# Two attention loops pipelined one tile deeper, with the output and last normalisations made group by group inside attention 1

**Profiler page.** How to read it: one execution, slowest core, us unless ns; L and a number is a source line. 1 busy time by engine, 2 the same in 40 slices (tenths; PEclk the granted TensorE clock), 3 DMA queues, 4 the chain that set the end, 5 groups by cost and what they waited for, 6 DMA issues and landing times.

```text
span 578.5 us, 10124 instructions
## 1 busy us (share of the span) xinstructions
PE 474.0 (82%) x3829; PEld 366.7 (63%) x3829; DVE 291.9 (50%) x827; ACT 186.5 (32%) x355; POOL 154.5 (27%) x181
## 2 busy tenths in 40 slices
PE   2668899888736999999999999995898878850697
PEld 1434556555426888889999999994465655530376
DVE  4526566666444766243233323356557775539501
ACT  1343344443422444411112112130345553330341
POOL 8713011011013001082332144765011000307300
PEclk9789899999855999999999999998559997755599
DMA  8668663510000001101010102004324351000001
GB/s 245 173 182 270 143 161 80 142 30 14 2 2 0 1 1 37 37 1 37 1 37 0 36 24 52 0 1 109 91 60 118 67 140 27 1 1 0 1 19 54
DMA packets 37292, 34.69 MB, mean 60 GB/s; under 512 B 18176, under 2 KB 29056, under 8 KB 37248
## 3 DMA queue, kind: packets, MB, share of 16 engines
q1 hardware_dynamic: 35136, 33.05, 21.6%
q10 hardware_dynamic: 2112, 1.05, 0.6%
HBM read 20.85 MB, written 13.24 MB: 59 GB/s over the span
## 4 chain that ended last, share of the span: by engine, by line
PE 70%; DVE 15%; issue 7%; POOL 5%; ACT 3%; DVEq 0%; ACTq 0%; POOLq 0%
PE bank L1223 19%; PE bank L1128 7%; PE bank L1076 5%; PE bank L1217 5%; PE bank L1219 5%; PE bank L1218 5%; DVE negmax L773 3%; PE bank L1094 3%; PE bank L1107 3%; PE bank L1100 3%; PE bank L1319 3%; PE bank L1328 2%; PE bank L1075 2%; DVE xs L710 2%; PE bank L1154 2%
## 5 line engine op out<-in xcount | busy, mean ns | idle before, releaser
L1223 PEld LDWEIGHTS bank<-w2b,hid 128*128 128x128 f32 x1024 | 119.8, 192 | 2.7 <-issue 0.5
L1223 PE MATMUL bank<-w2b,hid 128*128 128x128 f32 x1024 | 121.0, 276 | 0.0
L773 DVE TENSOR_REDUCE negmax<-bank 128x4 fp32r<-128x480 f32 x128 | 83.0, 653 | 46.5 <-PE bank L1076 46.3
L553 ACT ACTIVATE pT<-bank 120x512 f32<-120x512 f32 x128 | 69.5, 600 | 31.4 <-PE bank L1100 18.1
L1076 PE MATMUL bank<-kd,qs 128*128 128x480 f32 x128 | 71.0, 564 | 3.4 <-issue 2.1
L627 ACT ACTIVATE hid<-bank 128x512 f32<-128x512 f32 x48 | 28.7, 599 | 112.7 <-PE bank L1219 110.9
L397 POOL COPY vb<-vals 120x128 f32<-120x128 f32 x32 | 9.4, 299 | 183.8 <-PE bank L1128 176.2
L1217 PE MATMUL bank<-xh,w1h 128*128 128x512 f32 x128 | 54.4, 425 | 1.5 <-DVE hid L930 1.5
L1219 PE MATMUL bank<-xh,w1l 128*128 128x512 f32 x128 | 51.2, 400 | 0.0
L1218 PE MATMUL bank<-xl,w1h 128*128 128x512 f32 x128 | 50.9, 398 | 0.0
L471 POOL TENSOR_TENSOR x_all<-x_all,ytmp 128x512 f32<-128x512 f32 x24 | 30.9, 1291 | 73.0 <-DVE ytmp L936 67.1
(11 more groups left out here) (174 smaller groups left out, 714.8 us busy)
## 6 DMA issues: line engine op xcount, KB each, us to landing
qs<-qx SPq DMA_DIRECT2D x32, 192.0 KB
kd<-kx SPq DMA_DIRECT2D x128, 45.0 KB
qx<-qh SPq DMA_DIRECT2D x16, 256.0 KB, 3.2
kx<-hid SPq DMA_DIRECT2D x3, 720.0 KB, 6.7
qx<-ql SPq DMA_DIRECT2D x8, 256.0 KB, 4.4
w1b<-in_w SPq DMA_DIRECT2D x8, 256.0 KB, 2.7
w2b<-in_w SPq DMA_DIRECT2D x8, 256.0 KB, 3.2
kx<-yo_all SPq DMA_DIRECT2D x2, 960.0 KB, 8.9
```

The source lines that it names most:

```text
L553: nc.scalar.activation(pT[0:S2, j, :, :], ST[j][0:S2, :].rearrange("k (g q) -> k g q", g=G), ACT.Exp, scale=SCALE).then_inc(a["probs"], 1)
L773: V.tensor_reduce(negmax[:, g, :, MAXROW], SQ[(5 * b + g) % 2][:, 0:J * S2].rearrange("p (j k) -> p j k", j=J), X, ALU.max, negate=True).t ...
L1223: last = T.matmul(bank[s % 2][:, b * D:(b + 1) * D], hid[s % 2][:, k, b * P:(b + 1) * P], w2b[s // TG][:, k, :], start=(k == 0), stop=(k = ...
```

**Timings so far.**

| what | value |
|---|---|
| measured, median of 3 runs | 578.78 us (573.85 to 582.28) |
| profiled execution | 580.26 us, span 578.5 us |
| mean granted clock of TensorE | 0.882 |
| busy: TensorE, VectorE, ScalarE, GpSimd | 474.0, 291.9, 186.5, 154.5 us |
| one tile of attention 1, from one fourth maximum to the next (448.22 to 453.69) | 5.47 us |
| one tile of attention 0, the same point (107.38 to 114.06) | 6.68 us |
| in that tile of attention 1, last score block to max_rows (447.13 to 448.92) | 1.79 us |
| statistics of the last tile of attention 1 end, first transposes of the last FFN begin | 517.87, 541.47 us |
| busy of TensorE in 525 to 540 us | 1.11 of 15 us, granted clock 0.50 |
| one small VectorE operation in the chains of the roots (128x16) | 0.18 to 0.20 us |

**Reference program.**

```python
def ln(x): return (x - mean(x)) / sqrt(var(x) + 1e-5)
x = x + mha(ln(x), ctx, mask) @ Wo.T + bo                  # attention 0, masked softmax
x = x + moe(ln(x))                                         # 8 experts, top 2, capacity 640, relu
x = x + ln(attn(ln(x), ctx) @ Wout.T) * g_out + b_out      # attention 1, softmax without a mask
x = x + gelu(ln(x) @ w1 + b1) @ w2 + b2                    # last FFN, 128 -> 512 -> 128
```

**Modification.** Both attention loops run one iteration more, and pv, the exponentials and the output of a tile move one iteration later against its scores: iteration i has max_rows and scoresT of tile i, the scores of tile i+1, pv of tile i-1 in two halves and the output projection of tile i-2. The turned-back result goes to the upper half of bank 1; groups of queries three and four use bank 0.

In attention 1 the first three groups of four tiles are normalised, multiplied by the gain, added to x and normalised again within the loop. GpSimd makes the root and two Newton steps of each in 19 small linked operations (`pooled_rstd`) with the power operation, ScalarE applies scale and shift, GpSimd multiplies and adds, VectorE takes the statistics of x. The first two groups are also turned within the loop. The last group is made after the loop, on VectorE, with its two powers on GpSimd, while TensorE runs the last FFN on the first groups. The diff below is cut; semaphores and helpers that only rename are left out.

```diff
-        def normalised_output(eng, tiles):
-
-            y, x, part = yo_all[:, tiles, :], x_all[:, tiles, :], [P, tiles.stop - tiles.start, D]
-            yield eng.tensor_tensor(y, y, wide(mv[4][:, tiles, 0], part, 2), ALU.subtract)
-            yield eng.tensor_tensor(y, y, wide(rs[4][:, tiles], part, 2), ALU.mult)
-            yield eng.tensor_tensor(y, y, wide(go_b[:, :], part, 1), ALU.mult)
-            yield eng.tensor_tensor(x, x, y, ALU.add)
+        def tiles_turned_at(l, i):
+
+            n = (i - 8 - 3 * l) // 4
+            return n if (i - 8 - 3 * l) % 4 == 0 and 0 <= n < IN_LOOP[l] else None
+
+        def tiles_turned_before(l, i):
+
+            return sum(tiles_turned_at(l, k) is not None for k in range(-1, i))
+
+        def group_after(i, delay):
+
+            n = (i - delay) // 4
+            return n if (i - delay) % 4 == 0 and 0 <= n < TG - 1 else None
...
+            def pooled_rstd(m, st, part, signal):
+
+                half = st[:, part, :].rearrange("p b (h s) -> p b h s", h=2)
+                mean, var, r = mv[m][:, part, 0], mv[m][:, part, 1], rs[m][:, part]
+                w, v, minus, tt, ts = pooled[:, 0, part], pooled[:, 1, part], shift[:, part], nc.gpsimd.tensor_tensor, nc.gpsimd.tensor_scalar
+                link(tt(w, half[:, :, 0, 1], half[:, :, 1, 1], ALU.subtract))
+                link(tt(var, half[:, :, 0, 2], half[:, :, 1, 2], ALU.add))
+                link(tt(mean, half[:, :, 0, 1], half[:, :, 1, 1], ALU.add))
+                link(tt(w, w, w, ALU.mult))
+                link(ts(v, var, 1.0 / D, EPS, ALU.mult, ALU.add))
+                link(ts(w, w, 0.25, None, ALU.mult))
+                link(tt(v, v, w, ALU.add))
+                link(tt(r, v, minus_half[:, 0:1].to_broadcast([P, part.stop - part.start]), ALU.pow))
+                link(ts(mean, mean, 0.5, None, ALU.mult))
+                for _ in range(2):
+                    link(tt(w, v, r, ALU.mult))
+                    link(tt(w, w, r, ALU.mult))
+                    link(ts(w, w, -0.5, 1.5, ALU.mult, ALU.add))
+                    link(tt(r, r, w, ALU.mult))
+                link(tt(w, mean, r, ALU.mult))
+                ts(minus, w, -1.0, None, ALU.mult).then_inc(signal, 1)
+
+            def power(n, part):
+
+                pool.wait_ge(pow_in, n + 1)
+                nc.gpsimd.tensor_tensor(sq[:, part], ve[:, part], minus_half[:, 0:1].to_broadcast([P, part.stop - part.start]),
+                                        ALU.pow).then_inc(pow_out, 1)
...
+            def output_rstd(n):
+                pool.wait_ge(at[1]["out_stat"], TT * n + TT)
+                pooled_rstd(4, st_all, slice(TT * n, TT * n + TT), y_rstd)
+
+            def output_added(n):
+                group = slice(TT * n, TT * n + TT)
+                pool.wait_ge(y_norm, n + 1)
+                link(nc.gpsimd.tensor_tensor(yo_all[:, group, :], yo_all[:, group, :], wide(go_b[:, :], [P, TT, D], 1), ALU.mult))
+                pool.wait_ge(x_biased, TG + n + 1)
+                nc.gpsimd.tensor_tensor(x_all[:, group, :], x_all[:, group, :], yo_all[:, group, :], ALU.add).then_inc(x_updated, 1)
+
+            def tiles_rstd(n):
+                pool.wait_ge(x_stat, TT * n + TT)
+                pooled_rstd(5, st_all, slice(TT * n, TT * n + TT), ln[1]["rstd"])
+
+            def last_bias(n):
+                group = slice(TT * n, TT * n + TT)
+                if n < TG - 1:
+                    pool.wait_ge(ln[1]["tile"], n + 1)
+                else:
+                    pool.wait_ge(ln[1]["last_tile"], 1)
+                nc.gpsimd.tensor_tensor(x_all[:, group, :], x_all[:, group, :], wide(b2_b[:, :], [P, TT, D], 1), ALU.add).then_inc(f_bias, 1)
...
+                    if l == 1 and group_after(i + 2, 6) is not None:
+                        output_rstd(group_after(i + 2, 6))
+                    if l == 1 and group_after(i + 2, 8) is not None:
+                        output_added(group_after(i + 2, 8))
+                    if l == 1 and group_after(i + 2, 9) is not None:
+                        tiles_rstd(group_after(i + 2, 9))
+                    if l == 1 and group_after(i + 2, 11) is not None:
+                        last_bias(group_after(i + 2, 11))
...
-            pool.wait_ge(ld_f, 16 * N_LD_F)
-            pool.wait_ge(at[1]["q_tile"], B)
-            nc.gpsimd.tensor_tensor(x_all[:, :, :], x_all[:, :, :], wide(bon_b[:, :], [P, B, D], 1), ALU.add).then_inc(o_bias, 1)
-            pool.wait_ge(o_bias, 1)
-            pool.wait_ge(o_rstd, 1)
-            for n, ins in enumerate(normalised_output(nc.gpsimd, slice(DVE_TILES, B))):
-                ins.then_inc(o_pool, 1)
-                pool.wait_ge(o_pool, n + 1)
-
-            for tg in range(TG):
-                group = slice(tg * TT, (tg + 1) * TT)
-                pool.wait_ge(ln[1]["tile"], tg + 1)
-                nc.gpsimd.tensor_tensor(x_all[:, group, :], x_all[:, group, :], wide(b2_b[:, :], [P, TT, D], 1), ALU.add).then_inc(f_bias, 1)
+            output_added(2)
+            tiles_rstd(2)
+            power(0, slice(B - TT, B))
+            power(1, slice(B - TT, B))
+            last_bias(2)
+            last_bias(3)
...
+            def normalised_group(dst, src, m, n):
+                for b in range(TT):
+                    x_b = TT * n + b
+                    last = nc.scalar.activation(dst[:, b, :], src[:, x_b, :], ACT.Identity, bias=shift[:, x_b:x_b + 1], scale=rs[m][:, x_b:x_b + 1])
+                return last
...
-                for i in range(-1, B + 1):
+                for i in range(-1, B + 2):
+                    if there(i - 1):
+                        exps(i - 1, (0, 1))
+                    if group_turned_at(i - 1) is not None:
+                        turned_queries(l, group_turned_at(i - 1))
+                    if group_projected_at(i - 1) is not None:
+                        high_queries(l, group_projected_at(i - 1))
+                    if tiles_turned_at(l, i - 1) is not None:
+                        turned_tiles(l, tiles_turned_at(l, i - 1), bank[0])
+                    if there(i - 1):
+                        exps(i - 1, (2, 3))
+                    if there(i - 2):
+                        oT_copy(i - 2)
                     if there(i - 1):
                         o_copy(i - 1)
-                    if there(i):
-                        exps(i, (0, 1))
-                    if group_turned_at(i) is not None:
-                        turned_queries(l, group_turned_at(i))
-                    if group_projected_at(i) is not None:
-                        high_queries(l, group_projected_at(i))
-                    if there(i - 1):
-                        oT_copy(i - 1)
-                    if there(i):
-                        exps(i, (2, 3))
-
-            def turned_tiles(l):
+                    if l == 1 and group_after(i, 7) is not None:
+                        n = group_after(i, 7)
+                        act.wait_ge(y_rstd, n + 1)
+                        normalised_group(yo_all[:, TT * n:TT * n + TT, :], yo_all, 4, n).then_inc(y_norm, 1)
+                    if l == 1 and i < B + 1 and group_after(i, 10) is not None:
+                        normalised_tiles(1, group_after(i, 10))
...
+                if n == 0:
+                    normalised_tiles(1, 2)
+                elif n < TG - 1:
+                    turned_tiles(1, n + 1, bank[1 + n])
...
+            def rstd_by_power(n, part):
+
+                pows[0] += 1
+                V.tensor_scalar(ve[:, part], mv[n][:, part, 1], EPS, None, ALU.add).then_inc(pow_in, 1)
+                dve.wait_ge(pow_in, pows[0])
+                dve.wait_ge(pow_out, pows[0])
+                r, w = rs[n][:, part], nw[:, part]
+                for root in (sq[:, part], r):
+                    link(V.tensor_tensor(w, ve[:, part], root, ALU.mult))
+                    link(V.tensor_tensor(w, w, root, ALU.mult))
+                    link(V.tensor_scalar(w, w, -0.5, 1.5, ALU.mult, ALU.add))
+                    link(V.tensor_tensor(r, root, w, ALU.mult))
...
-                maxes(0, (0,))
-                for i in range(-1, B + 1):
-                    if there(i + 1):
-                        maxes(i + 1, (1, 2))
-                    if there(i - 1):
-                        norm_o(i - 1)
-                    if there(i + 1):
-                        maxes(i + 1, (3,))
-                    if group_projected_at(i) is not None:
-                        low_queries(l, group_projected_at(i))
-                    if there(i + 1):
-                        with_max(i + 1)
+                for i in range(-1, B + 3):
+                    late = group_projected_at(i - 1) is not None
+                    if there(i - 2):
+                        norm_o(i - 2)
+                    if there(i - 3):
+                        tile_stat(i - 3)
+                    if l == 1 and group_after(i, 9) is not None:
+                        n = group_after(i, 9)
```

(207 more changed lines are left out.)

54 lines of the change are left out of this document (19 added, 35 removed).

**Estimate beforehand.** Bounds: VectorE's chain after attention 1 with TensorE nearly still; inside the attentions, TensorE waiting for VectorE, no engine full. Sum: 578.8 - 26 (tail) + 4 (clock) - 11 (loops) + 2 (drains), about 548 us, range 538 to 560.

**Effect.** The kernel now needs 3.3% less time.

The changed kernel takes 559.16 us (median of 4 runs, 557.21 to 563.41) against 579.33 us; the ratio is 0.967, with a 95% interval of 0.958 to 0.977. It became faster, but by about two thirds of what was forecast, and one of the three forecast gains is a loss. A later set of six executions gave 560.55 us and a ratio of 0.970 (0.965 to 0.974). Executions more than 1.5% above the fastest of their kernel are left out of the ratios. The profiled execution took 560.94 us, span 559.2 us.

A forecast was written before the change was run, and what follows sets the result against it.

The forecast's parts named there:

- the three forecast gains: Forecast savings: 26 us after attention 1, 7 us in attention 1 and 4 us in attention 0.
- The tail: After attention 1: only the last group stays on the chain, 34 to 35 us instead of 60.6; clock may cost 4.
- A term: In the last group's chain after attention 1: two GpSimd powers, estimated at 0.5 us each.
- Attention 0: With pv a tile later, a tile falls from 6.68 to about 6.4 us: 4 us less, 1 us lost for drain.
- Attention 1: With pv a tile later, a tile falls from 5.47 to about 5.0 us: 7 us less, 1 us lost for drain.
- The step that failed: In attention 1: GpSimd nearly idle, 3.21 of 25 us; a group's 19 small operations twice take some 8 us.
- The deeper loop in attention 1: Division and turn run beside max_rows: about 5.0 us a tile, bounded by VectorE, 7 us less in all.
- The strongest rival: GpSimd small operations take 1 us or more, three groups lose about 11 us each: about 581 us; no separate chance given.

**Why the prediction was right in the tail and wrong in attention 1.**

**The tail, forecast 26 us less and some 4 us back for the clock: right.** The forecast was that only the last group of four tiles would stay on the chain behind attention 1, while TensorE starts the last FFN. The stretch from the last addition of the maxima to the end went from 73.2 to 51.8 us, 21.5 us less, and TensorE's idle time in it from 29.8 to 10.2 us. With only the deeper loops and the old tail it was 72.4 us, so this gain belongs to the in-loop normalisation. From the last statistics of attention 1's output to the end it is now 37.3 us (521.9 to 559.2) where 34 to 35 was worked out. A term was mis-sized: a GpSimd power of 128x4 takes 1.0 us and not 0.5, and VectorE waits 4.5 us, not 2, for the first one, because the third group's roots stand ahead of it in GpSimd's list. It matters little, since TensorE waited only 2.5 us for the last group. Putting that power ahead of the third group's roots did not shorten the tail (53.4 us); TensorE then waited 2.7 us for the third group.

**Attention 0, forecast 4 us less: near in size, but mostly by the clock.** An undisturbed tile went from 6.68 to 6.44 us (forecast 6.4), and the 15 tiles from 102.0 to 99.1 us. But one tile carries 2.3 of these 3.0 us (9.70 us at a granted clock of 0.82 before, 7.44 at 1.00 after), and with only the deeper loops this tile took 9.80 us again and attention 0 101.9 us. The eleven tiles behind it, at 1.00 in both traces, took 73.9 and 73.1 us: at the same clock the deeper loop gained 0.8 us there. The forecast took the gain of one undisturbed tile for all tiles; the tile behind the one in which a group of queries is projected went from 6.7 to 7.5 us.

**Attention 1, forecast 7 us less: wrong, and nearly the whole miss.** It took 99.6 us instead of 93.9, that is 5.6 us more where 7 less was forecast. These 12.6 us are a little more than the whole difference (11.5 us) between the forecast gain of 30.8 us and the 19.3 us between the two profiled spans. The step that failed is the one that called GpSimd nearly idle and so put the normalisations in the loop at nothing in the sum. Their amount was put too low as well (8 us for the two chains of 19 small operations of a group, where each chain took 6.2 us, that is 12.4), but they still fit into the some 20 us of a group; the order of the list was not looked at. With the deeper loops alone and nothing of the normalisations in the loop, the 15 tiles took 84.9 us and the kernel 566.1 us against 577.5. The 14.7 us between 84.9 and 99.6 come out so:

- 4.9 us are a hole. GpSimd's first chain of roots (444.34 to 450.55) stands ahead of the fourth group's query tiles, TensorE waits 4.2 us for them, and the tile takes 9.97 us instead of 5.11, as the same tile did with GpSimd making those query tiles first.
- 2.8 us are the work itself: with the hole gone, tiles four to fifteen took 67.0 us with all of the in-loop work and 64.3 us without it, both at a granted clock of 1.00.
- 8.0 us go with the granted clock in the tiles behind the hole, against the same tiles of that execution: 1.4 us in the four tiles right behind it and 6.6 us in the last four, where the clock was 0.53 from 478 to 500 us. Tiles at the lower of the two levels (1.2 of 2.4 GHz) took up to 8.8 us instead of 5.9.
- The first three tiles were 1.0 us shorter (clock 0.65 against 0.56).

So 7.7 us, the hole and the work, are shown to come from the in-loop normalisation. The 8.0 us are not: the same in-loop work also ran with the clock at 1.00 from the fourth tile on.

**The deeper loop in attention 1** met the forecast in size for another reason than the forecast gave. The 15 tiles went from 93.9 to 84.9 us with only the deeper loops, and undisturbed ones from 5.48 to 5.12 us (forecast 5.0). But over tiles four to eleven, at 1.00 in both traces, it gained 0.8 us; 7.5 of the 9.0 us are the last four tiles, where the granted clock was 0.74 before and 1.00 after. The forecast had no term for the clock in the attentions.

**The clock also hides the hole.** Taking the hole away alone, with the fourth group's query tiles ahead of the first roots, left the median where it was, 561.1 us against 560.6 in six executions each; attention 1 then took 99.6 us at 0.74. Faster executions did occur without it, though: three of fourteen (four of them with the last group's first power earlier as well) took 549.7 to 552.2 us, and none of ten of the changed kernel less than 557.0. Leaving out three quarters of ScalarE's in-loop normalisation as well brought 546.9 us, 14 us less, though only 1.7 us of that is the missing work: attention 1 took 84.9 us at 0.92. Of the 14.7 us between these two traces in attention 1, 9.4 lie ahead of the first in-loop root, where both kernels do the same work and only the clock differs (0.54 against 0.81). The work left out comes later and cannot account for that part.

**The strongest rival, forecast 581 us:** it needed small GpSimd operations of 1 us or more. They take 0.20 us with 0.07 us between them, so it did not happen. It looked at the right engine, but at its load and not at its order.

**The main cause of the measured outcome** is the tail: TensorE running the last FFN while the last group is normalised brought 21.5 us (73.2 to 51.8 us), more than the net gain of 19.3. With only the deeper loops the kernel took 566.1 us, with the whole change 559.2 and, in a later set, 560.6: the in-loop normalisation gives 20.6 us in the tail and takes most of it back in attention 1, 7.7 us by the hole and its own work and 8.0 us with the clock.

**What stays open.** What sets the stretches of low clock. Two falls of the clock follow long idle times of TensorE: in the changed kernel the clock is 0.50 right behind the 4.2 us hole, and with ScalarE's work in another slot it fell from 1.00 to 0.51 about 1 us behind an idle time of 2.9 us. Others do not: with the fourth group's query tiles ahead of the first roots the clock fell with no wait of TensorE above 1.5 us. The fall near 479 us in the changed kernel comes at a wait of 0.9 us for the exponentials, and the same wait in the same tile left the clock at 1.00 when GpSimd made both the fourth group's query tiles and the last group's first power earlier. Low stretches also stand in the kernel before, and at the start of attention 1 in every trace, so they do not need the in-loop work. Whether the amount of ScalarE's work, its place ahead of the exponentials, the changed data or something outside these made them rare in one kernel was not settled; the kernel that did all of this work ahead of the copy of pv's result took 557.5 us, made a new hole and so cannot tell place from amount. A kernel with ScalarE's work spread singly over the tiles was not tried.

**What to carry to other kernels.**

Before work is moved onto an engine that looks idle, write down what stands behind it in that engine's list and when the bottleneck engine wants it: 3 us of work in 25 says nothing of a 6 us chain ahead of an item that is due at once. Compare stages at the same granted clock: here the same hole was worth 4.9 us in the tile and nothing in the median, and a deeper loop that seemed to gain 9 us in attention 1 gained 0.8 us in the eight tiles that both traces ran at the full clock. Before a low clock is put down to a change, look whether it began before the changed work did. Where executions of one kernel spread by 3%, list the clock of each: 549.7 us came with a mean of 0.918 and 566.6 us with 0.882.

**What the runs showed of the hardware.**

The granted clock was low for long while TensorE was busy: 0.50 over 10 us in which TensorE was busy 9.41 us, in a run of the changed kernel with GpSimd's list reordered (the fourth group's query tiles ahead of the first roots). The Trainium skill, "TensorE: Matmul & The Clock Gate", section "What's actually happening", says of the clock gate that "the default state is throttled, and activity releases the throttle". The trace agrees on the two levels and on the fall behind the 4.2 us hole (from 1.00 to 0.50); it differs in the 10 us just named, where the clock stays at 0.50 with TensorE busy, and there the measurement decides.

A VectorE operation of 128x4 took 1.15 us instead of 0.16 us when it began while GpSimd ran one of 128x512; both ended together, at 536.7:

```profile
535.40 1.27 POOL L457 TENSOR_TENSOR x_all<-x_all,b_b 128x512 f32<-128x512 f32 x1
535.54 1.15 DVE L819 TENSOR_TENSOR nw<-ve,sq 128x4 f32<-128x4 f32 x1 [1.19 <-POOL sq L416]
...
536.73 0.16 DVE L820 TENSOR_TENSOR nw<-nw,sq 128x4 f32<-128x4 f32 x1
```

The Trainium skill, "SBUF — State Buffer", section "SBUF: two separate sides", says that these two engines share a port pair by an exclusive lock, and that the one that comes second is blocked for the whole instruction of the first; a VectorE operation takes part in this when it has two inputs in SBUF, against a GpSimd operation that reads SBUF. Both hold here, and the trace agrees: 1.0 us lost on one operation.

On ScalarE, scale and shift of a 128x128 tile in SBUF took 0.48 us, four of them in a row 1.65 us; GpSimd's power of 128x4 took 1.04 us where its product of the same size took 0.20 us.
